# Indirect scatters and gathers on GpSimd: issued a few at a time along the attention and decay stages instead of in runs

**Profile.** The page is one execution under the profiler, slowest core; times in us unless marked ns, Lnnn a source line. Parts: engine busy times, 40 slices in busy tenths (PEclk is TensorE's granted clock), DMA queues, the critical chain, the costliest instruction groups (busy, mean ns, idle before and its releaser), DMA issues. The chain is left out here.

```text
span 4560.4 us, 74420 instructions
## 1 busy us (share of the span) xinstructions
PE 3719.4 (82%) x21802; PEld 1983.8 (44%) x21802; DVE 3278.3 (72%) x6678; ACT 2140.1 (47%) x3740; POOL 1924.8 (42%) x2046
## 2 busy tenths in 40 slices
PE   1627999989999898999947994488888786999999
PEld 0111222332333332333216883255555555777777
DVE  6737788888888888888815664555556566777777
ACT  1012666666666666666636773122222233444444
POOL 0311033322223323332234553466666653777776
PEclk9976999999999999999978997699999998999999
DMA  2982111121122222222003331000000001000000
GB/s 74 353 302 39 24 30 35 30 37 32 34 36 37 38 37 38 37 37 37 11 23 121 105 105 53 16 30 29 28 28 28 28 19 33 24 23 23 23 23 23
DMA packets 132977, 237.52 MB, mean 52 GB/s; under 512 B 27632, under 2 KB 32952, under 8 KB 132600
## 3 DMA queue, kind: packets, MB, share of 16 engines
q1 hardware_dynamic: 115736, 200.51, 16.4%
q0 software_dynamic: 16384, 33.59, 2.5%
q10 hardware_dynamic: 576, 0.02, 0.0%
HBM read 89.74 MB, written 144.31 MB: 51 GB/s over the span
## 5 line engine op out<-in xcount | busy, mean ns | idle before, releaser
L1143 ACT ACTIVATE b_probs<-b_ps_s 128x512 f32<-128x512 f32 x2048 | 1173.8, 596 | 708.1 <-PE b_ps_s L1187 670.0
L940 DVE TENSOR_REDUCE b_maxes<-b_ps_m 128x1 f32<-128x1024 f32 x1024 | 1215.6, 1214 | 268.7 <-PE b_ps_m L1175 266.0
L1187 PE MATMUL b_ps_s<-b_qs,b_ks 99*128 99x512 bf16 x2048 | 788.9, 390 | 54.8 <-DMA b_ks<-b_k_parts 15.2
L1175 PE MATMUL b_ps_m<-b_ks,b_qs 96*128 96x512 bf16 x2048 | 642.5, 396 | 113.5 <-DVE b_maxes L940 92.0
L1881 POOL TENSOR_TENSOR e_act_lo<-e_act,e_act_hi 128x512 fp32r<-128x512 f32 x384 | 521.8, 1359 | 239.4 <-DVE e_act_hi L1810 239.4
L1199 PE MATMUL b_ps_o<-b_probs,b_vs 128*32 128x512 f32 x4096 | 559.6, 619 | 23.6 <-ACT b_probs L1143 22.8
L1187 PEld LDWEIGHTS b_ps_s<-b_qs,b_ks 99*128 99x128 bf16 x2048 | 199.3, 98 | 845.6 <-ACT b_probs L1143 668.8
L2082 ACT ACTIVATE e_act<-e_ps_h,e_bias 128x512 f32<-128x512 f32 x384 | 264.3, 689 | 411.6 <-PE e_ps_h L2136 290.9
L1985 DVE TENSOR_TENSOR e_act<-e_act,e_ps_g 128x512 f32<-128x512 f32 x384 | 261.5, 681 | 145.9 <-ACT e_act L2082 145.9
L814 POOL TENSOR_TENSOR b_rstd<-b_mv,b_eps 128x8 f32<-128x8 f32 x32 | 6.5, 202 | 744.5 <-DVE b_mv L921 744.5
L1175 PEld LDWEIGHTS b_ps_m<-b_ks,b_qs 96*128 96x128 bf16 x2048 | 188.7, 100 | 301.5 <-DVE b_maxes L940 179.3
(11 more groups left out here) (434 smaller groups left out, 7415.9 us busy)
## 6 DMA issues: line engine op xcount, KB each, us to landing
slots_out<-nothing SPq DMA_DIRECT2D x17, 4096.0 KB, 29.8
b_qs<-b_q_parts SPq DMA_DIRECT2D x96, 256.0 KB, 9.1
c_xin<-slots_in SPq DMA_DIRECT2D x71, 256.0 KB, 2.6
slots_out<-c_y_out SPq DMA_DIRECT2D x71, 256.0 KB, 2.0
b_q_parts<-b_qparts SPq DMA_DIRECT2D x16, 768.0 KB, 3.6
a_x<-in_x_dram SPq DMA_DIRECT2D x8, 1024.0 KB, 10.2
normalised_t<-d_xT SPq DMA_DIRECT2D x16, 512.0 KB
e_xb<-normalised_t SPq DMA_DIRECT2D x32, 256.0 KB, 2.8
```

The costliest lines, as they stand in the source:

```text
L940: nc.vector.tensor_reduce(maxes[:, kv, u:u + 1], ps_m[:, u % 2], AX.X, ALU.max).then_inc(m_free, 1)
L1143: nc.scalar.activation(probs[:, s % PROBS, j * HALF:(j + 1) * HALF], ps_s[:, j % 2], ACT.Exp).then_inc(exp_done, 1)
L1175: last = nc.tensor.matmul(ps_m[:, u % 2, half * HALF:(half + 1) * HALF], qs[0:STACK, buffer, h * PX + qt * P:h * PX + qt * P + P], ks[0:ST ...
L1187: nc.tensor.matmul(ps_s[:, j % 2], ks[0:rows, parity, kv * PX + tt * P:kv * PX + tt * P + P], qs[0:rows, parity, h * PX + half * HALF:h * ...
```

**Starting point.**

| | us |
|---|---|
| median of 3 runs (4561.16 to 4569.98) | 4566.6 |
| the profiled execution, its own time | 4562.08 |
| its span in the trace | 4560.4 |
| PE busy (share of the span) | 3719.4 (82%) |
| VectorE busy | 3278.3 (72%) |
| ScalarE busy | 2140.1 (47%) |
| POOL busy | 1924.8 (42%) |
| the 256 scatters, busy | 248.1 |
| the 256 gathers, busy | 247.2 |

**Reference program.**

```python
x = x + L0_conv(gn(x)); x = x + L1_conv(gn(x))
t = to_tokens(x)
t = t + L2_attn(ln_t(t))      # 8 heads, 2 key/value heads, softmax over 1024 tokens
t = t + L2_ffn(ln_t(t))       # mixture: 8 experts, the 2 best of each token, weighted
t = t + L3_attn(ln_t(t))      # decaying attention without softmax, complex phases
t = t + L3_ffn(ln_t(t))       # second mixture, again 2 of 8
```

**Patch.** The 16 scatters of an image no longer stand in a row. `scatter(m, first, last)` issues some of them; the first call of an image carries the old waits. In body n four scatters of image n-1 come behind `pick_places` and ahead of the normalisation of image n+2, two in step 26 and two in step 27; two more follow at step 31, and the other ten in body n+1, one at each of steps 0 to 9, between the `part_three` calls. Ahead of each of these POOL waits for the first exponential of its step. In the last body the steps are gone: the ten left of image 14 are issued at once ahead of the normalisation of image 15, and image 15's 16 follow as before.

In the decay stage `gather(m, first, last)` is called in each of the twelve slots with a from 1 to 3, for one or two gathers, ahead of whatever else POOL does in the slot, and behind a wait for that slot's `masked`. Before, six gathers stood ahead of `scales(n+1, 0)` at (1,3); now the six are at (1,0) twice, (1,1), (1,2) twice and (1,3). The first three of these are followed by `with_tables` (two gathers ahead of it) and so on. The gathers of image 0, at the start of the stage, stay in one run.

```diff
+SOON = 6
-            def scatter(m):
-                pool.wait_ge(slot_done, m + 1)
-                wait_apart(pool, xn_done[1], 2 * (m + 1), passed)
-                for k in range(2):
-                    for j in range(TILES):
+            def scatter(m, first, last):
+                if first == 0:
+                    pool.wait_ge(slot_done, m + 1)
+                    wait_apart(pool, xn_done[1], 2 * (m + 1), passed)
+                for i in range(first, last):
...
+                earlier_one = finish and not (isinstance(n, int) and n < 2)
+                def paced(m, i, s):
+                    if steps and s:
+                        wait_apart(pool, exp_done, GROUP * (STEPS * n + s) + 1, passed)
+                    scatter(m, i, i + 1)
...
-                if prepare:
-                    for k, dst, rows in ((0, q_parts, P), (1, k_parts, KV * DK)):
-                        for half in range(2):
-                            part_three(dst, rows, n + 1, k, half)
+                for s in range(2 * TILES - SOON):
+                    if earlier_one:
+                        paced(n - 2, SOON + s, s)
+                    if prepare and s and s <= len(parts):
+                        dst, rows, k, half = parts[s - 1]
+                        part_three(dst, rows, n + 1, k, half)
                 if finish:
                     scales(n - 1, 1)
                     normalise(n - 1, 1)
                     count_earlier(n - 1)
                     pick_places(n - 1)
+                    for i in range(SOON - 2):
+                        paced(n - 1, i, SLOTS_AT + 1 + i // 2)
                 if norm_ahead(n):
                     scales(n + 2, 0)
                     normalise(n + 2, 0)
                 if finish:
-                    scatter(n - 1)
+                    for i in range(SOON - 2, SOON):
+                        paced(n - 1, i, STEPS - 1)
+                if isinstance(n, int) and n == IMAGES:
+                    scatter(n - 1, SOON, 2 * TILES)
...
-        GATHER_PARTS = ((0, 6), (6, 11), (11, 16))
+        GATHERS_AT = {(1, 0): 2, (1, 1): 1, (1, 2): 2, (1, 3): 1, (2, 0): 1, (2, 1): 1, (2, 2): 2, (2, 3): 1,
+                      (3, 0): 1, (3, 1): 1, (3, 2): 2, (3, 3): 1}
...
-                    if c == 2 and a and gathers(n):
-                        gather(n + 2, a - 1)
+                    if a and gathers(n):
+                        first = sum(some for at, some in GATHERS_AT.items() if at < (a, c))
+                        if steps:
+                            wait_apart(pool, inner_done, 4 * (4 * n + a) + c + 1, passed)
+                        gather(n + 2, first, first + GATHERS_AT[a, c])
```

More of the change, by code:

```diff
@@ L872, in pick_places @@
                                         ).then_inc(picked_done, 1)
-            def scatter(m):
-                pool.wait_ge(slot_done, m + 1)
-                wait_apart(pool, xn_done[1], 2 * (m + 1), passed)
-                for k in range(2):
-                    for j in range(TILES):
[L880 to L883, removed]
+            def scatter(m, first, last):
[3 more added lines that the diff above has]
+                for i in range(first, last):
+                    j = i % TILES
+                    nc.gpsimd.indirect_dma_start(
+                        out=slots_in, out_offset=bass.IndirectOffsetOnAxis(ap=slot[:, i:i + 1], axis=0),
+                        in_=xn[1][:, j * P:(j + 1) * P], in_offset=None).then_inc(scattered, 16)
             def body(n, parity):
                 finish, prepare, steps = parts_of(n)
+                earlier_one = finish and not (isinstance(n, int) and n < 2)
[3 more added lines that the diff above has]
+                    scatter(m, i, i + 1)
                 if isinstance(n, int) and n < 0:
@@ L889, in body @@
                     normalise(0, 0)
-                if prepare:
-                    for k, dst, rows in ((0, q_parts, P), (1, k_parts, KV * DK)):
-                        for half in range(2):
-                            part_three(dst, rows, n + 1, k, half)
+                parts = [(dst, rows, k, half) for k, dst, rows in ((0, q_parts, P), (1, k_parts, KV * DK))
+                         for half in range(2)]
+                for s in range(2 * TILES - SOON):
[4 more added lines that the diff above has]
+                        part_three(dst, rows, n + 1, k, half)
                 if finish:
@@ L2342, in decay_stage @@
         N_LOADS = 20
-        GATHER_PARTS = ((0, 6), (6, 11), (11, 16))
+        GATHERS_AT = {(1, 0): 2, (1, 1): 1, (1, 2): 2, (1, 3): 1, (2, 0): 1, (2, 1): 1, (2, 2): 2, (2, 3): 1,
+                      (3, 0): 1, (3, 1): 1, (3, 2): 2, (3, 3): 1}
+        assert sum(GATHERS_AT.values()) == 2 * TILES
         def positive(eng, s, value):
@@ L2440, in _, with gather @@
         def _(pool):
-            def gather(m, part):
-                if part == 0:
+            def gather(m, first, last):
+                if first == 0:
                     positive(pool, combined, 2 * m)
@@ L2448, in gather @@
                     wait_apart(pool, now_copied, 2 * m + 2, passed)
-                for i in range(*GATHER_PARTS[part]):
+                for i in range(first, last):
                     nc.gpsimd.indirect_dma_start(
@@ L2461, in made @@
                 pool.wait_ge(const, count[0])
-            for part in range(len(GATHER_PARTS)):
-                gather(0, part)
+            gather(0, 0, 2 * TILES)
             made(pool.memset(ones[:], 1.0))
```

**Forecast.** POOL was no bound, but its order was: gathers ahead of `scales(n+1, 0)` kept ScalarE, PE and VectorE waiting. Terms +4 - 14 - 12 = -22 us gave 4543 us, range 4526 to 4568.

**After the run.** Faster: a run takes 0.54% less time than it did.

The changed kernel takes 4545.6 us (median of 5, 4540.6 to 4548.4) beside 4570.0 us for the kernel before (median of 5): a ratio of 0.9946, interval 0.9932 to 0.9959, so 24 us less. The forecast was 4543, 22 less. The profiled execution took 4540.6 us, 21.5 less than that of before.

| stretch | before, us | after, us | difference |
|---|---|---|---|
| attention, images 0 to 14 | 1813.5 | 1814.0 | +0.5 |
| decay, bodies 0 to 14 | 832.8 | 805.6 | -27.2 |
| all else (code that is the same in both) | 1914.1 | 1919.3 | +5.2 |

The account below looks back on a forecast made before the run.

Parts of the forecast that it names:

- The gathers, -14: Decay stage: two gathers ahead of `with_tables` fill idle time, scales start 1.0 us earlier in 14 bodies; -4 to -14.
- Rival B: Decay stage: six gathers still precede the scales, idle time becomes starts and waits; -3, about 4562 us, chance 0.22.
- D: Decay stage: new waits for `masked` of (1,3) hold the scales back; about 4580 us, chance 0.02.
- The clock, -12: Decay stage, (2,2) to (3,0): earlier chains keep full clock in six bodies; three quarters of about 15 us, ends 0 and -15.
- their 3.3 us gap: Decay bodies 5 and 12: POOL gap inside the gather run stays; only the 1.0 us counted, 6 more possible with the clock.
- Rival C: Gathers matter more: bodies 5 and 12 also keep the clock, loads absorb all; -35, about 4530 us, chance 0.14.
- The scatters, +4: Attention: five scatters among SP's loads delay the last load 1.1 us; 0.3 us an image taken, ends 0 and +14.
- a run in the attention cost nothing: Attention, six steps from step 29: the scatter run delays nobody, so taking scatters out of it brings 0.
- Rival A: Attention: full DMA engines pass 1.1 us to PE every image, waits shrink gathers' gain; +10, about 4574 us, chance 0.10.
- E: Attention steps 0 to 9: scatter issues slow beside VectorE, delaying POOL's third parts; about 4556 us, chance 0.02.
- the tail: Stage's end: twelve scatters precede image 15's normalisation, ending about 2343.1; cost 0, up to +2 us.

Follow-up runs that it names:

- The pair alone: Kernel before with only its first two gathers put at slot (1,0), ahead of `with_tables`: 4543.2 us, ratio 0.9943.
- scatters' half: Kernel before with only the scatters spread as in the change, gathers left in runs of six, five and five: 4569.1 us, ratio 0.9996.
- pair behind: Changed kernel with the two gathers of slot (1,0) put behind `with_tables`: 4569.9 us, ratio 1.0000.
- ten among the loads: Changed kernel with its ten late scatters in one run at attention step 6, amid SP's loads: 4546.3 us, ratio 0.9954.
- the first try to go further: Changed kernel with two gathers instead of six ahead of `scales(n+1, 0)`, 14 behind it: 4581.5 us, ratio 1.0025.
- best kernel: Changed kernel with four gathers straight behind `scales(n+1, 0)` and one gather moved from slot (2,2) to (3,3): 4514.3 us, ratio 0.9881.
- with the run: Kernel before with its run of six gathers put behind `scales(n+1, 0)`, nothing spread: 4532.3 us, ratio 0.9924.
- with four: Changed kernel with four of the six gathers put straight behind `scales(n+1, 0)`, without a wait: 4523.8 us, ratio 0.9903.

**Why the prediction was right, and where its steps were not.**

The forecast of -22 us met a measured -24, and the larger part of it came by the mechanism that it named. Its three terms fared differently, and that their sum fits is in part luck.

**The gathers, -14: right.** POOL's order ahead of `scales(n+1, 0)` was the bound. The idle 1.17 us went, ScalarE's wait fell to 2.29 us (2.4 forecast), slot (2,3) to 7.61 (7.7), images that keep the clock to 52.6 (52.7): 1.1 us each, so 15.4 for 14 bodies. Over the 11 bodies among 1 to 13 without a gap in the run, ScalarE begins to normalise 0.96 us sooner on average. The pair alone, put ahead or behind, carries or takes the whole gain, so Rival B ("six before and six now") is out. The four waits cost 0.15 us together, where 0.1 to 0.2 each had been allowed for, and D is out.

**The clock, -12: mis-sized, and its rule failed.** The step said that a chain ahead of body 3's keeps the clock, so that six bodies (2, 4, 6, 7, 8, 10) would get it back. Bodies 2, 4 and 8 did (images 3.2 to 3.75 us shorter, the chain's 1.1 included), 6 and 7 in half of the stretch (1.5 and 2.5), 10 not (0.4); bodies 3 and 13, which had it before, lost it (1.6 us longer each). PE's second transpose and what follows it, body 8 and then body 10 of the changed kernel, timeline:

```profile
3382.64 0.66 PE L2941 MATMUL d_ps_x<-ident,d_xn 128*128 128x128 f32 x4 [1.00 <-ACT d_xn L2848]
3385.31 0.65 PE L2941 MATMUL d_ps_x<-ident,d_xn 128*128 128x128 f32 x4 [1.34 <-ACT d_xT L2858]
...
3487.76 0.66 PE L2941 MATMUL d_ps_x<-ident,d_xn 128*128 128x128 f32 x4 [1.00 <-ACT d_xn L2848]
3490.43 1.11 PE L2941 MATMUL d_ps_x<-ident,d_xn 128*128 128x128 f32 x4 [1.34 <-ACT d_xT L2858]
```

The same waits to a hundredth, and one body goes on at 2.4 GHz, the other at 1.2. The kernel before already spoke against the rule: its bodies 2 and 7 lost the clock although their scales start 7.86 and 8.08 us behind `masked`, no later than body 3's (8.09). Those of bodies 4, 6, 8 and 10 start 8.8 us behind it. In these four the clock holds at (0,3), where body 3 loses it: that slot takes 5.65 us in place of 6.36, so `masked` comes 0.7 us earlier against POOL's list. The row of body 4 in the earlier trace rows also begins 2.6 us late; over its whole slot the clock is 0.70, low for three fifths of the time and not half:

```profile
3167.47:3179.00 11.53, 8.22 (x80) 5.10 (x72) 0.97 (x3) 6.12 (x13) 8.81 (x11) 0.70 0.08 22
```

In the image lengths the six bodies are 14.6 us shorter, 6.6 of it the chain's; of the other 8.0, bodies 3 and 13 take back 5.4 (the chain's 1.1 each counted) and body 5 1.6. So the term was worth about 1 us in these two traces and not 12. An earlier chain makes the loss from (2,2) to (3,0) hardly rarer, but shorter. By the traces' clock records, 7 to 9 of the bodies 1 to 13 lose it with the old order ahead of the scales (before, scatters' half, pair behind), and the clock stands low for 44 to 58 us in all; it is 6 to 8 bodies and 31 to 34 us in the six kernels whose pair stands ahead of `with_tables` and the other four ahead of the scales, and none in the five with two gathers or none ahead of the scales. Which body it hits is not set by the lateness of its chain; what sets it stays open. The step should have been low time summed over the bodies, not a list of bodies.

**Bodies 12, 0 and 14, not counted.** The forecast left bodies 5 and 12 their 3.3 us gap. In body 12 the gap follows the second gather, and `with_tables` now stands behind that: POOL works through it. Slot (2,3) fell from 14.6 to 7.6 us, and the whole image, before and after, as stretches:

```profile
3581.90:3640.80 58.90, 45.97 (x434) 31.33 (x434) 32.41 (x133) 16.46 (x33) 35.53 (x39) 0.91 0.09 27
...
3564.83:3617.40 52.57, 44.30 (x434) 29.96 (x434) 32.53 (x133) 16.46 (x33) 35.55 (x39) 0.97 0.10 30
```

In body 5 the gap lies between the two gathers of the pair and stayed (57.6 us). Body 0 is 5.2 us shorter (2.05 in slot (2,3), 1.2 at (0,1), 1.9 at (0,3), where the clock is low for less time), and body 14, which gathers nothing, 1.5. The decay stage's 27.2 us are then 15.4 of the chain, 1.0 of the clock as forecast, and beyond the chain 5.2 of body 12, 4.1 of body 0 and 1.5 of body 14. These last three, 11 us that the forecast did not have, stand where its clock term should have been; that the sum came out is luck in this part. Of Rival C, body 12 and the loads came true, body 5 did not.

**The scatters, +4: mis-sized, no cost shows.** That a run in the attention cost nothing was right: the six steps from step 29 of image 1 take 24.73 us without it, 24.76 in image 0 (24.6 in the earlier trace rows). The transfers do lie in the loads' way, and PE's wait for `b_ks` grew by 6.2 us in these two traces (10 forecast) where ten among the loads make 9.4; but the time does not show it: the scatters' half alone is between -5.9 and +2.3 us. That VectorE's work covers all of the wait, and not three quarters, is the likely reading; no run tried it by itself. Rival A would have needed the time to follow the wait; it doesn't. E is out by the 977 ns. At the tail POOL's last scatter ended at 2345.66 against 2343.1 forecast (the stage itself ran 1.7 us later here), and the moments came 1.22 us after it: 0 was right, with little to spare.

**What to carry to other kernels.**

On an engine that is busy 42% of the time the order can be worth more than the work: ask for each instruction that others wait for what stands ahead of it in its queue, and put what nobody waits for behind it or into its idle places. Moving a run is enough; spreading it brought at most some 4 us here beyond the place of its first two. Then look at what the moved work now falls on: the first try to go further was to be 44 us faster than the changed kernel and was 36 slower; giving one copy of 16 columns to another engine won 16 of them back. And check a forecast term by term, since a sum can fit while one of its terms does not.

**What was not expected of the hardware.**

Some small VectorE operations stood until POOL's elementwise products beside them ended: the copy from uint32 to float (2.94 in place of 0.17 us) and the difference of two 128x8 tensors (1.21 and 0.78 in place of 0.17). On ScalarE the copy took 0.22 us in all 16 bodies. The products of `masked`, which take one operand from PSUM, run beside them at their usual 0.66 us (3423.88 to 3424.54, beside POOL's product from 3423.45 to 3424.72). The Trainium skill, SBUF — State Buffer, section "SBUF: two separate sides", says that VectorE and GpSimd share a port pair as an exclusive lock, for VectorE operations in a 2-port mode or with two SBUF inputs (these only against a GpSimd operation that reads SBUF), held for the whole instruction. The traces agree, and go further in one point: the copy, begun during the first of three back-to-back products, waited for all three. That the lock is the cause was not tried by itself, and no run shows the mode of the copy; that the wait ends with a product of POOL is shown in each body where one stood (13 copies with two gathers ahead, 11 differences with the run, 11 with four).

The place of the clock's loss moved with the work: at (0,3) and from (2,2) to (3,0) before, at (0,3) alone in most bodies of the best kernel, and from (3,2) on with two gathers ahead, where PE had waited 3.77 us for VectorE behind the standing copy.
